# Expert stage of an attention and mixture-of-experts kernel: split f32r on 23 blocks of 256 rows against plain f32 on 39 blocks of 128 rows, with buffer rows of 576 bytes

**Trace summary.** The page is one execution under the profiler, slowest core; times in us unless marked ns, Lnnn a source line. Parts: engine busy times, 40 slices in busy tenths (PEclk is TensorE's granted clock), DMA queues, the critical chain, the costliest instruction groups (busy, mean ns, idle before and its releaser), DMA issues.

```text
span 425.6 us, 10824 instructions
## 1 busy us (share of the span) xinstructions
PE 372.6 (88%) x4183; PEld 333.3 (78%) x4183; DVE 290.7 (68%) x774; ACT 182.5 (43%) x400; POOL 149.2 (35%) x141
## 2 busy tenths in 40 slices
PE   2999999999988999998899998889985589999910
PEld 1878899879877888987888897778875589999810
DVE  5688676798664667866566888456881558888805
ACT  4673333672212366221246633124650456666600
POOL 2022533050452102055211317743357234655530
PEclk9999999999998999999999999999998599999985
DMA  7702977949110099001000101234343545678119
GB/s 259 203 2 58 235 193 191 150 115 187 27 33 14 8 165 142 17 29 31 10 8 2 49 22 51 76 84 137 113 122 123 140 141 150 196 204 230 59 47 249
DMA packets 50210, 45.46 MB, mean 107 GB/s; under 512 B 5155, under 2 KB 43616, under 8 KB 50160
## 3 DMA queue, kind: packets, MB, share of 16 engines
q1 hardware_dynamic: 44416, 38.94, 39.1%
q0 software_dynamic: 2496, 4.24, 3.0%
q10 hardware_dynamic: 3248, 1.60, 1.4%
HBM read 26.61 MB, written 19.06 MB: 107 GB/s over the span
## 4 chain that ended last, share of the span: by engine, by line
PE 67%; DVE 8%; issue 7%; another core or an unknown queue 5%; ACT 5%; POOL 3%; DMA 3%; ACTq 0%; POOLq 0%; DVEq 0%
PE ps L1365 7%; PE ps L1400 7%; PE ps L1239 7%; PE ps L1241 6%; PE ps L1240 6%; PE ps L1372 6%; PE ps L1344 6%; PE ps L1327 6%; PE ps L1574 5%; PE ps L1392 3%; ACT hT L738 2%; PE ps L1284 2%; DMA zin<-zbuf 2%; PE ps L1577 2%
## 5 line engine op out<-in xcount | busy, mean ns | idle before, releaser
L693 ACT ACTIVATE os<-ps 128x260 f32<-128x260 f32 x64 | 24.9, 389 | 114.6 <-PE ps L1372 97.6
L495 POOL TENSOR_TENSOR on<-tcs,rden 128x1024 f32<-128x1024 f32 x16 | 30.5, 1904 | 91.1 <-DVE rden L926 91.1
L578 POOL DMA_INDIRECT zbuf<-z,yb x46 | 46.6, 1012 | 43.8 <-DVE z L1155 35.9
L913 DVE TENSOR_TENSOR state<-ps,state 128x260 f32<-128x260 f32 x64 | 27.3, 427 | 44.4 <-ACT os L693 41.0
L1574 PE MATMUL ps<-W,hT_hi 128*128 x176 | 45.4, 348 | 7.1 <-DVE z L1155 6.0
L1365 PE MATMUL ps<-vcs,am 128*64 128x65 f32 x1024 | 44.8, 228 | 2.6 <-issue 2.5
L903 DVE TENSOR_TENSOR am<-ps,pair 128x1024 f32<-128x1024 f32 x32 | 38.9, 1215 | 10.2 <-issue 6.4
L1365 PEld LDWEIGHTS ps<-vcs,am 128*64 128x64 f32 x1024 | 38.4, 140 | 7.7 <-issue 3.8
L738 ACT ACTIVATE hT<-ps,w1b 128x256 f32<-128x256 f32 x92 | 36.2, 477 | 19.0 <-PE ps L1241 10.0
L1327 PE MATMUL ps<-qT,kT 64*128 64x128 f32 x512 | 39.5, 287 | 3.9 <-issue 3.4
L1574 PEld LDWEIGHTS ps<-W,hT_hi 128*128 128x128 f32 x176 | 34.5, 196 | 9.5 <-issue 9.2
(11 more groups left out here) (147 smaller groups left out, 843.2 us busy)
## 6 DMA issues: line engine op xcount, KB each, us to landing
w1b<-w1s SPq DMA_DIRECT2D x23, 514.0 KB
ybuf<-blank SPq DMA_DIRECT2D x16, 520.0 KB, 9.0
win<-in_L_ffn_w SPq DMA_DIRECT2D x16, 256.0 KB, 3.5
w1s<-W SPq DMA_DIRECT2D x8, 512.0 KB, 4.5
yb<-ybuf SPq DMA_DIRECT2D x23, 130.0 KB
x_sb<-in_L_attn_x SPq DMA_DIRECT2D x4, 256.0 KB, 4.9
pair<-c_pair SPq DMA_DIRECT2D x16, 64.0 KB, 2.0
zin<-zbuf SPq DMA_DIRECT2D x4, 256.0 KB, 5.8
```

Of the source, the lines that this page charges most:

```text
L578: pool.indirect_dma_start(zbuf, bass.IndirectOffsetOnAxis(ap=yb[b % YR][:, h, D:D + 1].bitcast(U32), axis=0), z[:, b % ZR, h, :], None, bo ...
```

**Old kernel.**

- median of 3 runs: 428.3 us (426.67 to 430.45)
- the profiled execution: 427.45 us
- its span: 425.6 us
- mean granted TensorE clock: 0.963
- PE busy: 372.6 us (88%)
- VectorE (DVE) busy: 290.7 us (68%)
- ScalarE (ACT) busy: 182.5 us (43%)
- GpSimd (POOL) busy: 149.2 us (35%)
- DMA: 45.46 MB, mean 107 GB/s

**Computes.**

```python
def attention(x, Wq, bq, Wk, bk, Wv, bv, Wo, bo):        # x: (1, 2048, 128), 16 heads of 64
    Qp, Kp, V = relu(x @ Wq + bq), relu(x @ Wk + bk), x @ Wv + bv
    # cosformer: Q and K times cos and sin of pi/(2T) * t; causal linear attention
    S_cos, S_sin, z_cos, z_sin = running sums over t of k v^T and k
    num = qc @ S_cos + qs @ S_sin
    den = maximum(sum(qc * z_cos + qs * z_sin), 1e-6)
    return (num / den) @ Wo + bo

def ffn(x, gate_w, w1, b1, w2, b2):                      # E = 8 experts, F = 512
    top_w, top_idx = top_k(x @ gate_w, 2)
    combine = scatter(softmax(top_w), top_idx)
    h = gelu(einsum('td,edf->tef', x, w1) + b1)          # exact gelu
    y = einsum('tef,efd->ted', h, w2) + b2
    return einsum('ted,te->td', y, combine)

x = x + attention(layernorm(x), ...)
x = x + ffn(layernorm(x), ...)
```

**Change tried.** The expert stage runs in plain f32 instead of in split f32r, on 39 blocks of 128 rows. The splitting of w1 and w2 on ScalarE and GpSimd, the HBM buffer of split weights and the splitting of the rows and hidden values are gone; w1 is read from the input, w2 is loaded whole into SBUF at the end of attention, and b1 comes to each block by a matmul with the table. The table is built in two parts: 17 blocks when three stages are counted, the rest at the end. Rows in the row buffer are 576 bytes in place of 520, experts lie 4096 rows apart in place of 2048, and the buffer's blank rows are written from a tile of 16 rows per partition. The buffers in SBUF are deeper: 10 for rows, 6 for w1, 8 for results. The diff is cut to its core.

```diff
-TB = 2 * P
+TB = P
 UNITS = tuple((i, range(SC)) for i in range(NS - 1)) + ((NS - 1, range(2)), (NS - 1, range(2, SC)))
 NU = len(UNITS)
 
...
     return -(-(2 * tokens - E * (TB - 1)) // TB)
 
 
-TABLES = (2, 3, 4)
-FIRST = (0, full_after(T - SC * P), full_after(T - 2 * P))
+TABLES = (2, 4)
+FIRST = (0, full_after(T - SC * P))
 NB = (2 * T + E * (TB - 1)) // TB
-COUNT = (FIRST[1], FIRST[2] - FIRST[1], NB - FIRST[2])
-PLACES = E * T
-ROW = D + 2
-QC = PLACES // TB
-FW = F * 2 + FB
-W_AT = (2, 4, 6, 8, 10, 12)
-W_FRONT = (4, 9)
-LOW_BEFORE = ((0, 1), (1, 3), (3, 5), (5, 6))
-FIRST_DOWN = (6, 7, 0, 1, 2, 3, 4, 5)
-W2_AT = (0, 2, 4, 6, 8, 10)
-LOW2_BEFORE = ((2, 4), (4, 6), (6, 8))
+COUNT = (FIRST[1], NB - FIRST[1])
+PITCH = 2 * T
+PLACES = E * PITCH - T
+ROW = D + 16
+QC = E * T // TB
+BR = T // P
 SPREAD = ((0, 4), (4, 8))
-YR, ZR = 8, 6
-SPLIT_ON_ACT = 6
+ONE_Q, FULL_Q, START_Q, E_Q, AT_Q = 48, 56, 57, 58, 59
+YR, ZR, WR, XR = 10, 8, 6, 4
...
-        w1b = [sb("w1b0", [P, FW], F32R)]
+        w1b = [sb(f"w1b{k}", [P, F]) for k in range(2)]
+        xb = sb("xb", [P, XR, P])
...
+        w2_sb = sb("w2_sb", [P, E, F])
...
-            def weight_in(a):
-
-                if a >= 2:
-                    sp.wait_ge(stage_lo, a - 1)
-                if a < E:
-                    src, dst = w1[a], win[a % 2][:]
-                else:
-                    src = w2[FIRST_DOWN[a - E]].rearrange("(b p) d -> p b d", p=P)
-                    dst = win[a % 2][:].rearrange("p (b d) -> p b d", b=FB)
-                sp.dma_start(dst, src).then_inc(win_in[a % 2], 16)
-
-            def weight_out(a):
-
-                sp.wait_ge(stage_hi, a + 1)
-                sp.wait_ge(stage_lo, a + 1)
-                sp.dma_start(w1s[a, :, 0:2 * F], f32(stage[a % 2])).then_inc(stage_out[a % 2], 16)
...
-            def blank_out_next(k, m):
-
-                sp.dma_start(ybuf[0:PLACES, :].rearrange("(e s p) w -> p e s w", e=E, p=P)[:, :, SC * k + m, :],
-                             blank[:, None, :].broadcast_to([P, E, ROW])).then_inc(blank_out[k], 16)
...
+            def blank_next(e):
+
+                sp.dma_start(ybuf[e * PITCH:e * PITCH + T, :].rearrange("(p s) w -> p (s w)", p=P),
+                             blank[:].rearrange("p s w -> p (s w)")).then_inc(blank_out, 16)
...
-            def load_weights(b):
-                if b >= 3:
-                    sp.wait_ge(h_ok, (b - 2) * FB)
-                which = sp.value_load(tab[0:1, 0, b:b + 1], min_val=0, max_val=E - 1)
-                sp.dma_start(f32(w1b[b % 3][:]), w1s[bass.ds(which, 1), :, :].rearrange("e p n -> p (e n)")
-                             ).then_inc(w1_in[b % 3], 16)
-
-            def load_rows(b):
+                blank_next(2 + c)
+            for e in range(6, E):
+                sp.wait_ge(big_ps, QK_JOBS + 2 + 6 * (e - 6))
+                blank_next(e)
+            sp.dma_start(ybuf[PLACES:PLACES + TB, :], blank[:, 0, :]).then_inc(blank_out, 16)
+            for e in range(E):
+                sp.dma_start(b1q[e * QC // E:(e + 1) * QC // E, :], b1[e:e + 1, :].broadcast_to([QC // E, F])
+                             ).then_inc(b1_in, 16)
+            for i in (1, 2):
+                for c in range(SC):
+                    pair_in_next(i, c)
+            sp.wait_ge(big_ps, NS * QK_JOBS)
+            sp.wait_ge(v_ps, NS * V_JOBS)
+            for e in range(E):
+                sp.dma_start(w2_sb[:, e, :].rearrange("p (b d) -> p b d", b=FB),
+                             w2[e].rearrange("(b p) d -> p b d", p=P)).then_inc(w2_in, 16)
+
+            def load_block(b):
+
                 if b >= YR:
-                    sp.wait_ge(z_out[(b - YR) % ZR], 32 * ((b - YR) // ZR + 1))
+                    sp.wait_ge(z_out[(b - YR) % ZR], 16 * ((b - YR) // ZR + 1))
                 at = sp.value_load(tab[0:1, 1, b:b + 1], min_val=0, max_val=PLACES)
-                sp.dma_start(yb[b % YR][:], ybuf[bass.ds(at, TB), :].rearrange("(h p) w -> p h w", p=P)
-                             ).then_inc(yb_in[b % YR], 16)
+                sp.dma_start(yb[b % YR][:], ybuf[bass.ds(at, TB), :]).then_inc(yb_in[b % YR], 16)
+                if b >= WR:
+                    sp.wait_ge(h_ps, 2 * (b - WR) + 2)
+                sp.dma_start(w1b[b % WR][:], w1[bass.ds(at // PITCH, 1), :, :].rearrange("e p n -> p (e n)")
+                             ).then_inc(w1_in[b % WR], 16)
 
             def unit_landed(u):
                 sp.wait_ge(y_out[u], 16 * 2 * len(UNITS[u][1]))
...
             for u in range(TABLES[0] + 1):
...
-            load_rows(0)
-            load_rows(1)
-            load_weights(0)
+            load_block(0)
+            load_block(1)
             sp.wait_ge(sc_ps, NS * PAIRS)
-            load_weights(1)
-            load_weights(2)
-            load_rows(2)
-            load_rows(3)
-            load_rows(4)
-            load_weights(3)
-            load_weights(4)
+            for b in range(2, FIRST[1]):
+                load_block(b)
...
-            def weight_low(a):
-
-                pool.wait_ge(stage_hi, a + 1)
-                if a < E:
-                    pool.tensor_tensor(stage[a % 2][:, F:], win[a % 2][:], f32(stage[a % 2][:, 0:F]), ALU.subtract
-                                       ).then_inc(stage_lo, 1)
-                else:
-                    each = W[:, FIRST_DOWN[a - E], :].rearrange("p (b s d) -> p b s d", b=FB, s=2)
-                    pool.tensor_tensor(each[:, :, 1, :], win[a % 2][:].rearrange("p (b d) -> p b d", b=FB),
-                                       f32(each[:, :, 0, :]), ALU.subtract).then_inc(stage_lo, 1)
...
-            def results_out(b, halves=range(2)):
-                pool.wait_ge(z_ok, b + 1 if b < NB - 1 else NB + halves[0])
-                for h in halves:
-                    pool.indirect_dma_start(zbuf, bass.IndirectOffsetOnAxis(
-                        ap=yb[b % YR][:, h, D:D + 1].bitcast(U32), axis=0),
-                        z[:, b % ZR, h, :], None, bounds_check=2 * T - 1, oob_is_err=False
-                    ).then_inc(z_out[b % ZR], 16)
+            def results_out(b):
+                pool.wait_ge(z_ok, b + 1)
+                pool.indirect_dma_start(zbuf, bass.IndirectOffsetOnAxis(ap=yb[b % YR][:, D:D + 1].bitcast(U32), axis=0),
+                                        z[:, b % ZR, :], None, bounds_check=2 * T - 1, oob_is_err=False).then_inc(z_out[b % ZR], 16)
...
+            for b in range(3):
+                results_out(b)
             for m in range(4):
                 rows_out(NS, m)
-            for b in range(NB - 1):
+            for b in range(3, NB):
...
-            def block_high(b):
-                act.wait_ge(xb_ps, b - 1)
-                act.activation(xb_hi(b), ps[:, 5, b % 2 * TB:b % 2 * TB + TB], ACT.Copy).then_inc(xbhi_ok, 1)
-
             def hidden(b):
 
+                if b == 0:
+                    act.wait_ge(tab_ok, 1)
+                if b == FIRST[1]:
+                    act.wait_ge(tab_ok, 2)
                 if b >= 2:
-                    act.wait_ge(hlo_ok, 2 * (b - 1))
+                    act.wait_ge(z_ps, b - 1)
                 for f in range(FB):
                     if f % 2 == 0:
                         act.wait_ge(h_ps, b * 2 + f // 2 + 1)
-                    act.activation(hT[:, b % 2, f, :], ps[:, b % 2 * 2 + f // 2, f % 2 * TB:f % 2 * TB + TB], ACT.Gelu,
-                                   bias=f32(w1b[b % 3][:, 2 * F + f:2 * F + f + 1])).then_inc(h_ok, 1)
-
-            def high_odd(b):
-
-                if b >= 2:
-                    act.wait_ge(z_ps, b - 1)
-                act.wait_ge(h_ok, b * FB + FB)
-                act.activation(hT_hi[:, b % 2, 2:4, :], hT[:, b % 2, 2:4, :], ACT.Copy).then_inc(hhi1_ok, 1)
-
-            def low_part(b, halves=range(2)):
-
-                act.wait_ge(z_ps, b + 1 if b < NB - 1 else NB + halves[0])
-                if b >= 2:
-                    act.wait_ge(z_ok, b - 1)
-                for h in halves:
-                    last = act.activation(zt[:, b % 2, h, :], low_of(b, h), ACT.Copy, scale=yb[b % YR][:, h, D + 1:D + 2])
-                last.then_inc(zt_ok, 1)
-
-            x_turned(NS)
+                    act.activation(hT[:, b % 2, f, :], ps[:, b % 2 * 2 + f // 2, f % 2 * P:f % 2 * P + P], ACT.Gelu,
+                                   bias=b1t[:, f, b:b + 1]).then_inc(h_ok, 1)
...
-            def block_low(b):
-                dve.wait_ge(xbhi_ok, b - 1)
-                dve.tensor_tensor(xb_lo(b), ps[:, 5, b % 2 * TB:b % 2 * TB + TB], f32(xb_hi(b)), ALU.subtract
-                                  ).then_inc(xblo_ok, 1)
-
-            def halves(b, q):
-
-                if b >= 2 and q == 0:
-                    dve.wait_ge(z_ps, b - 1)
-                here = slice(2 * q, 2 * q + 2)
-                if b < SPLIT_ON_ACT and q == 1:
-                    dve.wait_ge(hhi1_ok, b + 1)
-                else:
-                    dve.wait_ge(h_ok, b * FB + 2 * q + 2)
```

(251 more changed lines are left out.)

230 lines of the change are left out of this document (61 added, 169 removed).

**Predicted.** TensorE was taken to bound the expert stage. The sum 428.3 - 1.8 - 12.7 + 3 + 1 - 1.5 gave 416.3 us, and about 2 us less idle before 320 us made it 414.5 us, range 406 to 423.

**After the run.** The kernel now needs 3.1% less time.

| | before | new kernel |
|---|---|---|
| median | 427.5 us | 414.5 us (414.3 to 415.3) |
| ratio | | 0.969, 95% interval 0.964 to 0.974 |
| profiled execution / its span | 427.45 / 425.6 us | 414.5 / 412.5 us |
| mean granted clock | 0.963 | 0.953 |

13.0 us faster, 3.1%. Some executions of the kernel before, timed beside the experiments, were slower at a lower clock, and the ratios leave them out.

The account below looks back on a forecast made before the run.

Parts of the forecast that it names:

- TensorE bounds the stage: Expert stage, about 295 to 407 us: TensorE runs the 23 expert blocks there and is the bound.
- The price of a block: Expert blocks on TensorE: 39 new ones at 2.10 us, 81.9 us, against 23 at 3.64 us, 83.7 us: 1.8 us less.
- The ready blocks end the loss in the middle: TensorE, 320 to 340 us: 17 ready blocks, 36 us of work, remove nearly all of the 12.7 us lost.
- New waits of 3 us: Between short expert blocks: waits for VectorE, which places the last tokens, may add 3 us.
- the table's 1 us: Expert stage: the bias table's matmuls may add 1 us.
- 2 us less before 320 us: Before 320 us: idle time shrinks by about 2 us as VectorE loses its splitting.
- 1.5 us less in the last attention stage: Last attention stage, 260 to 280 us, idle 4.0 us while GpSimd partly splits weights: 1.5 us less, an estimate.
- The padding lies off the path: Row buffer: padding rows to 576 bytes lies off the path; no term in the sum.
- The way to a slower kernel: Expert blocks: register read, two DMA issues and waits make each 2.65 us, adding 21.5 us, 436 us; chance of slower 0.07.

**Why the total came true although its terms did not.**

The change made the kernel 13.0 us faster (427.5 to 414.5 us) because TensorE, which bounds the expert stage, has less to do and less to wait for. Its 39 blocks of 128 rows in plain f32 take 1.89 us each, 73.7 us, where 23 blocks of 256 rows in split f32r took 3.63 us each, 83.4 us: 9.7 us. With 0.22 us of extra transposes per block, 8.6 us in all, the new kernel took 425.0 us, 10.5 us more, and 8.7 us of that lie in the expert stage. So what the blocks cost TensorE is the main cause.

The number format is not what makes them cheaper. A row costs 14.2 ns in the old blocks (3.63 us for 256) and 14.8 ns in the new ones (1.89 us for 128). But the old blocks hold 5888 rows and the new ones 4992, for the same 4096 rows of two experts per token: smaller blocks leave less padding behind the rows of each expert. As an estimate from these prices, the old 5888 rows in plain f32 would take 46 x 1.89 = 86.9 us; no run shows it.

The second cause is that 17 blocks of 128 rows can run before the last tokens are placed. TensorE idles 7.1 us in the stage in place of 16.2 us. With 10 ready blocks the kernel took 420.7 us and idled 14.7 us there, and its stage was 3.6 us longer than the new kernel's. Together the two runs account for 12.3 of the 15.1 us by which the stage is shorter than before; the rest is not attributed.

Point by point:

- **TensorE bounds the stage: right.** From 341 to 389 us it is busy without a gap in the new kernel, while ScalarE idles 16 of 40 us.
- **The price of a block: this step failed.** 2.10 us was forecast and 1.8 us less in all; it is 1.89 us and 9.7 us less. The forecast took eight matmuls at the 1.98 us of one burst of the projection, which runs between other work. The new kernel's chain has the same 16 records of the projection behind matmuls of the attention state (128x130) and, below, right behind a block's matmuls of its own shape:

```profile
285.47 1.98 PE ps L1221 x16
...
302.66 1.80 PE ps L1221 x16
```

So that front is paid once in such a change of work, and not in every block. The Trainium skill's page "TensorE: Matmul & The Clock Gate", section "Back-to-back issue gap", says that the spacing of matmuls and not the latency of one sets sustained throughput. This trace agrees: in the new kernel's blocks a record of 0.275 us comes every 0.11 us.

- **The ready blocks end the loss in the middle: right in kind, too large.** 12.7 us were to go, the whole loss in 320 to 340 us; in these 20 us the new kernel still loses 6.5 us. Over the stage the idle time fell by 9.1 us, but 1.9 us more went to the half clock, so 7.2 us came back. The waits of 5.2 and 7.9 us were read as ones for data. They are waits for TensorE's signals, which reach ScalarE 3.6 and 11.1 us after the matmuls' recorded ends while GpSimd starts indirect DMAs back to back. With the last row scatters and the first result scatters spaced in the kernel before, both waits were gone, waits for rows and weights came in their place, and the time stayed (428.9 us). As the spacing also sends the last rows later, it is open how much the late signals cost by themselves.
- **New waits of 3 us, the table's 1 us, and 2 us less before 320 us: not told apart.** TensorE's other work in the stage grew by 1.8 us. Whatever TensorE waits for VectorE is part of the 7.1 us of idle time.
- **1.5 us less in the last attention stage: missed.** The expert stage starts 3.2 us later in the profiled execution. The idle time in 260 to 280 us did fall, from 4.0 to 2.6 us, but TensorE then ran 6.8 us at half clock from 277.9 us on. This is hardly the change's doing: the kernel before with its last indirect DMAs spaced, the same code up to that point, had such a stretch at 279.3 us and started its expert stage at 298.9 us.
- **The padding lies off the path: not borne out.** With rows of 520 bytes the new kernel took 417.7 us, some 3 us more, though its expert stage was as long. Whether the row length does that, ahead of the stage, is open.
- **The way to a slower kernel (2.65 us a block): did not come about.** A block's register read and two DMA issues lie beside TensorE's stream, 1.89 us with no gap.

The misses offset each other: 7.9 us too little for the blocks, against 5.5 us too much for the middle and 4.7 us for the start of the stage. The terms add up to 414.3 us, given as 414.5, from a starting time of 428.3 us where the measured one is 427.5 us. That 414.5 us came out is luck as to the terms.

**What to carry to other kernels.**

Price a stream of matmuls by the distance between the starts of equal groups in a stretch where the stream runs on, never by one burst between other work. Before comparing number formats, compare the cost per row and the rows, padding included: here the smaller block pays and the format does not. Before blaming data for a wait whose releaser has no name, set the recorded end of the awaited instruction beside the start of the waiter, and look at what the other engines issue in between. In a stage fed by a table, count how much work is ready before the late part must be, in rows: here 17 blocks in place of 10 took half of the idle time away.
